# A graph-attention kernel: the setup stages divided anew between ScalarE, VectorE, GpSimd and TensorE

## What was changed

WqT and WkT are written as fp16 high parts (ScalarE, times 256) and low parts (VectorE), and G is made of three fp16 products instead of one in fp32. The row w2 (from Wq and the bias of the key) and its sum over features move from TensorE to VectorE and go through a small DRAM buffer to be spread over the partitions; u is folded as before. ScalarE normalises h (ReLU with scale and bias per row) and takes T out of PSUM; GpSimd computes the scale and bias and no longer works on whole tiles; VectorE makes the low part of T and the two products with linear_i and linear_j. Wq and Wk are loaded in halves. The row sums of group 0 come later. The loops over groups on VectorE, ScalarE, GpSimd and SyncE are unrolled.

```diff
-        wt = vraw[:, 0:2 * C * D].rearrange("p (m c n) -> p m c n", m=2, c=C)
+        wt = vraw[:, 0:2 * C * D].bitcast(f16).rearrange("p (m a c n) -> p m a c n", m=2, a=2, c=C)
...
-            load_w(0, wq)
-            with nc.allow_non_contiguous_dma(reason="a vector of D floats, a feature to a partition"):
-                sp.dma_start(bkcol[:, :], bk.rearrange("(c p) -> p c", p=P)).then_inc(bkcol_in, 16)
-            load_w(1, wk)
+            for m, w in enumerate((wq, wk)):
+                for a in range(2):
+                    cs = slice(a * C // 2, (a + 1) * C // 2)
+                    sp.dma_start(wraw[m][:, cs], w.rearrange("(c p) n -> p c n", p=P)[:, cs]).then_inc(wqk_in[m][a], 16)
             load_xg(0, 0)
...
+            def store_t(g):
                 sp.wait_ge(t_lo, C * g + C)
                 sp.dma_start(tt_dram[ds(g * Q, Q)].rearrange("t p n -> p t n"),
                              tst[:, :, :, :, :].rearrange("p q a c n -> p q (a c n)")).then_inc(t_out, 16)
 
+            transpose_h(0)
+            sp.wait_ge(w2_ok, 1)
+            with nc.allow_non_contiguous_dma(reason="a vector of D floats, a feature to a partition"):
+                sp.dma_start(w2_dram.rearrange("c p -> p c"), w2col[:, :]).then_inc(w2_out, 16)
+            sp.wait_ge(w2_out, 16)
+            sp.dma_start(w2b[:, :], w2_dram.rearrange("c p -> (c p)").partition_broadcast(P)).then_inc(w2_in, 16)
+            transpose_h(1)
+            reload_xg(2)
             for g in range(NG):
-                group(g, g % 2, g + 2 < NG, g + 4 < NG)
+                if g == 0:
+                    store_t(g)
+                if g + 3 < NG:
+                    reload_xg(g + 3)
+                if g + 2 < NG:
+                    transpose_h(g + 2)
+                if g > 0:
+                    store_t(g)
...
-            def t_low(g):
-
-                for c in range(C):
-                    pool.wait_ge(t_hi, C * g + c + 1)
-                    nc.gpsimd.tensor_tensor(
-                        tst[:, :, 1, c, :], ttmp[c % 2].rearrange("p (q n) -> p q n", q=Q),
-                        tst[:, :, 0, c, :], ALU.subtract).then_inc(t_lo, 1)
...
+            for g in range(NG):
+                pool.wait_ge(x_stats, g + 1)
+                step_n.inc(nc.gpsimd.tensor_scalar(rstd[:, :], mv[:, :, 1], EPS, None, op0=ALU.add))
+                step_n.inc(nc.gpsimd.tensor_scalar(nbias[:, :], mv[:, :, 0], -1.0, None, op0=ALU.mult))
+                settle()
+                step_n.inc(nc.gpsimd.tensor_tensor(rstd[:, :], rstd[:, :], mhalf[:, :], ALU.pow))
+                settle()
+                nc.gpsimd.tensor_tensor(nbias[:, :], nbias[:, :], rstd[:, :], ALU.mult).then_inc(rstd_ok, 1)
 
...
-            for n in range(C + C // 2):
+            for n in range(2 * C):
                 act.wait_ge(wt_mm, n + 1)
-                nc.scalar.activation(wt[:, n // C, n % C], wt_ps[n % 6][:, :], ACT.Copy).then_inc(wt_act, 1)
-
-            def h_high(g, par, q):
+                nc.scalar.activation(wt[:, n // C, 0, n % C], wt_ps[n][:, :], ACT.Copy, scale=W_UP).then_inc(wt_hi, 1)
+
+            def h_high(g, q):
+
+                act.wait_ge(rstd_ok, g + 1)
+                nc.scalar.activation(xg[:, g % 2, q], xg[:, g % 2, q], ACT.Relu, scale=rstd[:, q:q + 1],
+                                     bias=nbias[:, q:q + 1]).then_inc(h_ok, 1)
+                if g > 0:
+                    act.wait_ge(ht_in[q], 16 * g)
                 act.wait_ge(h_ok, Q * g + q + 1)
-                if not (isinstance(g, int) and g == 0):
-                    act.wait_ge(ht_in[q], 16 * g)
-                nc.scalar.activation(hs[:, q, 0], xg[:, par, q], ACT.Relu).then_inc(h_hi, 1)
+                nc.scalar.activation(hs[:, q, 0], xg[:, g % 2, q], ACT.Copy).then_inc(h_hi, 1)
 
             def g_high(c):
                 act.wait_ge(g_mm, c + 1)
-                nc.scalar.activation(gmat[:, 0, c], g_ps[c][:, :], ACT.Copy, scale=HALF * G_UP).then_inc(g_hi, 1)
+                nc.scalar.activation(gmat[:, 0, c], g_ps[c][:, :], ACT.Copy, scale=HALF * G_UP / (W_UP * W_UP))\
+                    .then_inc(g_hi, 1)
 
             def w_high(m, dst, done):
                 act.wait_ge(w_in[m], 16)
                 nc.scalar.activation(dst[:, 0], wraw[m], ACT.Copy, scale=W_UP).then_inc(done, 1)
 
...
-
+            def v_high(g, q):
+                act.wait_ge(v_mm, Q * g + q + 1)
+                nc.scalar.activation(v[:, Q * g + q, 0], v_ps[q][:, :], ACT.Copy, scale=V_UP / W_UP).then_inc(v_hi, 1)
+
+            def t_high(g, c):
+
+                act.wait_ge(t_mm, C * g + c + 1)
+                if g > 0 or c >= 2:
+                    act.wait_ge(t_lo, C * g + c - 1)
+                nc.scalar.activation(ttmp[c % 2], t_ps[c][:, :], ACT.Identity, scale=1.0 / G_UP, bias=u_half[:, c:c + 1])\
+                    .then_inc(t_tmp, 1)
+                if c == 0 and g > 0:
+                    act.wait_ge(t_out, 16 * g)
+                act.wait_ge(t_tmp, C * g + c + 1)
+                nc.scalar.activation(tst[:, :, 0, c, :], ttmp[c % 2].rearrange("p (q n) -> p q n", q=Q),
+                                     ACT.Copy).then_inc(t_hi, 1)
+
+            w_high(2, wvp, wv_hi)
             for q in range(Q):
-                h_high(0, 0, q)
-            w_high(2, wvp, wv_hi)
-            for c in range(C - 2):
+                h_high(0, q)
+            for c in range(C):
                 g_high(c)
             for q in range(Q):
-                h_high(1, 1, q)
-            for c in range(C - 2, C):
-                g_high(c)
+                v_high(0, q)
+                h_high(1, q)
             w_high(3, w1p, w1_hi)
...
+            act.wait_ge(u_ok, 1)
+            for c in range(C):
+                t_high(0, c)
+            for q in range(Q):
+                h_high(2, q)
+            for g in range(1, NG):
+                if g == C:
+                    act.wait_ge(wv_lo, 1)
+                    act.wait_ge(wij_ok, 1)
+                    act.wait_ge(w1_lo, 1)
+                for q in range(Q):
+                    v_high(g, q)
+                    if g + 2 < NG:
+                        h_high(g + 2, q)
+                for c in range(C):
+                    t_high(g, c)
...
-            def ln_apply(g, par, q):
-                if q == 0:
-                    dve.wait_ge(rstd_ok, g + 1)
-                nc.vector.tensor_scalar(xg[:, par, q], xg[:, par, q], mv[:, q, 0:1], rstd[:, q:q + 1],
-                                        op0=ALU.subtract, op1=ALU.mult).then_inc(h_ok, 1)
-
...
+            def r_of(g, q):
+
+                if g == 0 and q == 0:
+                    dve.wait_ge(w2_in, 16)
+                    dve.wait_ge(u_ok, 1)
+                else:
                     dve.wait_ge(xg_used, Q * g + q)
-                nc.vector.scalar_tensor_tensor(rtmp, xg[:, par, q], 0.0, w2b[:, :], ALU.max, ALU.mult,
...
-            def t_evict(g, c):
-                dve.wait_ge(t_mm, C * g + c + 1)
-                if not (isinstance(g, int) and g == 0 and c < 2):
-                    dve.wait_ge(t_lo, C * g + c - 1)
-                nc.vector.tensor_scalar(ttmp[c % 2], t_ps[c][:, :], 1.0 / G_UP, u_half[:, c:c + 1],
-                                        op0=ALU.mult, op1=ALU.add).then_inc(t_tmp, 1)
...
+            def t_low(g, c):
+                dve.wait_ge(t_hi, C * g + c + 1)
+                nc.vector.tensor_tensor(tst[:, :, 1, c, :], ttmp[c % 2].rearrange("p (q n) -> p q n", q=Q),
+                                        tst[:, :, 0, c, :], ALU.subtract).then_inc(t_lo, 1)
...
 
-                dve.wait_ge(w1lin_ok, n + 1)
+                dve.wait_ge(w_in[3], 16)
+                dve.wait_ge(lin_in, 16 * 2)
+                link(nc.vector.tensor_tensor(w1lin[n], wraw[3], linb[:, n].unsqueeze(1).broadcast_to([P, C, D]), ALU.mult))
+                settle()
...
+            def wt_low(n):
+                dve.wait_ge(wt_hi, n + 1)
+                nc.vector.scalar_tensor_tensor(wt[:, n // C, 1, n % C], wt_ps[n][:, :], W_UP, wt[:, n // C, 0, n % C],
+                                               ALU.mult, ALU.subtract).then_inc(wt_lo, 1)
+
+            def fold_row(w, row, col):
+
+                for c in range(C):
+                    link(nc.vector.scalar_tensor_tensor(rtmp, w[:, c], HALF, row, ALU.mult, ALU.mult,
+                                                        accum_out=col[:, c:c + 1]))
+                    settle()
+
+            for n in range(2 * C):
+                wt_low(n)
+            stats_of(0)
             dve.wait_ge(wv_hi, 1)
             split_low(2, wvp, wv_lo)
...
             for q in range(Q):
-                ln_apply(1, 1, q)
-            for c in range(C - 1):
+                h_low(0, q)
+            for c in range(C // 2):
                 g_low(c)
-            for q in range(Q):
-                h_low(1, 1, q)
-            g_low(C - 1)
-
             dve.wait_ge(b_rows_in, 16 * 2)
-            dve.wait_ge(xg_used, Q)
```

(208 more changed lines are left out.)

31 lines of the change are left out of this document (4 added, 27 removed).

## What the kernel has to compute

```python
# layer 0, h: (4096, 512), adj: (4096, 4096)
h = jnp.maximum(_layernorm(x, axis=-1), 0.0)
query = h @ Wq + bq
key = h @ Wk + bk
value = h @ Wv + bv
a = query @ key.T / sqrt(512) + adj + adj
x = x + softmax(a, axis=-1) @ value
# layer 1
h = jnp.maximum(_layernorm(x, axis=-1), 0.0)
wh = (h @ weight).reshape(n, 8, 64)
e = leaky_relu(awh_i[:, None] + awh_j[None]) + (1.0 - adj)[:, :, None] * -1e10
out = einsum('ijh,jhf->ihf', softmax(e, axis=1), wh)
x = x + out.reshape(n, 512)
```

## Baseline

| | before |
|---|---|
| median of 3 runs | 1683.84 us (1678.02 to 1685.09) |
| profiled execution, its own time | 1681.68 us |
| span in the trace | 1679.8 us |
| PE busy | 1631.6 us, 97% |
| DVE busy | 1029.7 us, 61% |
| ACT busy | 444.7 us, 26% |
| POOL busy | 171.9 us, 10% |
| mean granted TensorE clock | 0.988 |

### Its profile

The page is one execution under the profiler, slowest core; times in us unless marked ns, Lnnn a source line. Parts: engine busy times, 40 slices in busy tenths (PEclk is TensorE's granted clock), DMA queues, the critical chain, the costliest instruction groups (busy, mean ns, idle before and its releaser), DMA issues.

```text
span 1679.8 us, 24688 instructions
## 1 busy us (share of the span) xinstructions
PE 1631.6 (97%) x7473; PEld 735.8 (44%) x7473; DVE 1029.7 (61%) x2507; ACT 444.7 (26%) x975; POOL 171.9 (10%) x189
## 2 busy tenths in 40 slices
PE   7899999999999999999999999999999999999966
PEld 3344444444444444444444444444444444444421
DVE  6888576655655555556665665656665665555624
ACT  3133322222222222222222222222222222222304
POOL 2333300000000000000000000000000000000035
PEclk9999999999999999999999999999999999999977
DMA  7455465555555555555555555555555555555879
GB/s 238 125 157 135 127 163 125 125 127 120 120 121 121 121 120 124 124 131 131 131 131 125 125 125 125 121 129 131 125 125 126 118 121 120 123 119 111 230 190 333
DMA packets 414149, 232.52 MB, mean 138 GB/s; under 512 B 343968, under 2 KB 343968, under 8 KB 413984
## 3 DMA queue, kind: packets, MB, share of 16 engines
q1 hardware_dynamic: 411552, 223.69, 54.8%
q0 software_dynamic: 2560, 8.39, 1.6%
HBM read 115.08 MB, written 33.56 MB: 88 GB/s over the span
## 4 chain that ended last, share of the span: by engine, by line
PE 88%; DVE 5%; POOL 2%; issue 2%; DMA 1%; SPq 1%; ACT 0%; POOLq 0%; DVEq 0%; ACTq 0%
PE bank L1088 87%; POOL v L556 2%; DVE h1t L757 1%; DVE stats L734 1%; DVE rows L745 1%; DVE rows L750 1%; SPq L351 1%; DMA v<-in_L_gnn_Wk_dram 1%; DMA v<-wh_scratch,idx_all 0%; POOL rstd L512 0%; DVE wijf L807 0%; DMA wh_scratch<-whs 0%; DVE v L762 0%; DMA h1t<-h1s 0%; DVE h1t L843 0%
## 5 line engine op out<-in xcount | busy, mean ns | idle before, releaser
L1088 PE MATMUL bank<-v,work 128*128 128x512 f16 x3072 | 693.5, 379 | 0.0
L1088 PE MATMUL bank<-ht,tb 128*128 128x512 f16 x3072 | 693.1, 379 | 0.0
L1088 PEld LDWEIGHTS bank<-ht,tb 128*128 128x128 f16 x3072 | 300.6, 98 | 362.4
L1088 PEld LDWEIGHTS bank<-v,work 128*128 128x128 f16 x3072 | 300.5, 98 | 362.3 <-DMA work<-gmat 0.7
L936 DVE CUSTOM_DVE_ANT_0 rows<-bank,rows 128x512 f32<-128x512 f32 x256 | 174.6, 682 | 346.1 <-PE bank L1088 346.0
L633 ACT ACTIVATE rows<-rows,shift 128x512 f32<-128x512 f32 x256 | 181.4, 709 | 408.5 <-DVE shift L946 408.5
L874 DVE SCALAR_TENSOR_TENSOR gmat<-rows,gmat 128x512 f16<-128x512 f32 x256 | 195.6, 764 | 4.2 <-ACT gmat L667 4.2
L930 DVE MAX8 cm<-rows 128x8 f32<-128x512 f32 x256 | 175.6, 686 | 0.2 <-DVE r_all L869 0.2
L933 DVE FIND_INDEX8 ci<-cm,rows 128x8 uint32<-128x512 f32 x256 | 175.3, 685 | 0.0
L667 ACT ACTIVATE gmat<-rows 128x512 f16<-128x512 f32 x256 | 154.9, 616 | 15.6 <-DMA work<-gmat 13.2
L653 ACT ACTIVATE whs<-bank 128x512 f32<-128x512 f32 x32 | 19.1, 597 | 405.9 <-PE bank L1088 405.9
(11 more groups left out here) (100 smaller groups left out, 676.7 us busy)
## 6 DMA issues: line engine op xcount, KB each, us to landing
rows<-in_adj_dram SPq DMA_DIRECT2D x256, 256.0 KB, 3.1
rows<-in_x_dram SPq DMA_DIRECT2D x8, 1024.0 KB, 6.2
tt_scratch<-rows SPq DMA_DIRECT2D x8, 1024.0 KB, 5.2
tb<-tt_scratch SPq DMA_DIRECT2D x32, 256.0 KB, 2.6
xt<-in_x_dram SPq DMA_DIRECT2D x32, 256.0 KB, 3.0
out_dram<-x SPq DMA_DIRECT2D x32, 256.0 KB, 3.5
wh_scratch<-whs SPq DMA_DIRECT2D x31, 256.0 KB, 3.4
ht<-out_dram SPq DMA_DIRECT2D x15, 512.0 KB, 4.9
```

Of the source, the lines that this page charges most:

```text
L1088: ins = nc.tensor.matmul(dst, a, b, start=first and n == 0 and m == 0, stop=last and n == len(cs) - 1 and m == 2)
```

## Measured

The edit hardly moved the run time (-0.26%).

| | before | after |
|---|---|---|
| median of 20 runs each | 1682.35 us | 1677.33 us (1675.64 to 1679.63) |
| span in the trace | 1679.8 us | 1677.4 us |
| first V matmul starts | 31.96 us | 27.48 us |
| main phase starts | 207.8 us | 204.1 us |
| DVE busy | 1029.7 us | 1002.6 us |

The ratio of the times is 0.9974 (95% interval 0.9968 to 0.9981), so 4.4 us were gained (3.2 to 5.4 us). In the traces the main phase starts 3.7 us sooner; what follows it, which the change leaves alone, took 1472.0 us before and 1473.3 us after. In the eight traces of these kernels it lies between 1470.2 and 1473.7 us, so that part varies by up to 3.5 us from one execution to another. The traced execution after took 1679.20 us by its own time, near the slow end of its 20 runs.

The account below looks back on a forecast made before the run. Only the main phase's start, 207.8 us before, can move, with TensorE the steady-state limit. About 6 us sooner, 2 us more waiting and perhaps 2 us back from the clock dip: 6 us gained, 1678 us; range 1670 to 1687 us.

Parts of the forecast that it names:

- the normalising has a mean of 0.67 us a tile: Steady state: VectorE gives up normalising, 0.67 us a tile, and this relief pays nothing there.
- V starts about 6 us sooner: Setup on TensorE: after G, V waits for the transposes of h and starts about 6 us before 31.96 us.
- The three fp16 products for G: Setup on TensorE: 48 fp16 matmuls in an estimated 10 us replace the fp32 G of 13.9 us, done near 26 us.
- The waits: TensorE in the setup: some 6 us at the third group, 1 to 2 us in each of the next two; about 11 us.
- The way to slower that I named: Statistics, GpSimd, ScalarE's in-order queue: each group's V held some 2 us, the third 10 us or more; about 1694 us.
- the late row sums of group 0 and the reload of their buffer: Added on the path in the setup: both come later; no size of their own given.
- The steady state: TensorE stays the limit either way, so VectorE's relief pays nothing there.
- 48 in 10 us: Pace of TensorE's matmuls before the main phase: 768 for V and T take about 164 us.
- 2 us back from the dip in clock: TensorE before the main phase: perhaps 2 us regained from a short stretch of lower clock.

## Review

### Why the prediction came out right, and which of its steps did not

I forecast 1678 us, within 0.5% of before, and the kernel took 1677.33 us as the median of 20 runs, 4.4 us less than before by the ratio (0.9974, interval 0.9968 to 0.9981). The sum was near, but partly by luck: the largest gain that a run shows was not in it, and the gain that it counted on isn't where the time came from.

- **What was gained: VectorE is no longer blocked by GpSimd.** This is the main cause, about half of the gain, and the prediction did not have it: it counted the two products with linear_i and linear_j only as more work for VectorE. Before the change GpSimd's two products of 128x2048, 4.50 us each, held up one VectorE instruction each, for 4.87 and 4.72 us instead of about 0.7 and 0.5 us, and both lay on the path to the low parts of V that TensorE waits for. With these two products alone moved to VectorE, where they took 3.2 and 2.6 us, the old kernel's main phase starts at 205.8 us instead of 207.8 us, against 204.1 us with the whole change, and the ratio is 0.9986 (0.9977 to 0.9996). The sign stood in the rows before: the normalising has a mean of 0.67 us a tile, which I took as its cost, but that is one instruction of 4.72 us and 31 of about 0.54 us. The other half of the gain goes with the other moves; the row sums on VectorE fell from 1175 to 685 ns each when GpSimd's low parts of T, 1.3 us each, left as well, and TensorE's first matmul starts 1.9 us sooner (4.2 instead of 6.1 us) with Wq loaded in halves. Neither was run by itself, so the cause of this half is not shown. The Trainium skill says in "SBUF — State Buffer", section "SBUF: two separate sides", that VectorE and GpSimd share a pair of ports: of a GpSimd instruction and a VectorE one that runs in a two-port performance mode, or that has two SBUF inputs while GpSimd's reads SBUF, whichever starts first has the pair for its whole length, and the other fully blocks. The trace agrees: the VectorE instruction issued 0.2 us behind the product took 4.87 us, to 0.6 us past the product's end, and 0.69 us without it.
- **"V starts about 6 us sooner" measured 4.5 us** (27.5 against 32.0 us), and the step from there to the end time did not hold. G being done sooner pays nothing by itself in the traces: with 16 matmuls that nobody needs put ahead of G, V starts 1.6 us later, but the ratio is 0.9975 and the main phase starts at 203.3 us, as TensorE's wait at the third group shrinks from 4.8 to 2.5 us. I added a head start of one engine to a sum whose end is set by the others. It came out near because what the others gained was of like size, which is luck.
- **The three fp16 products for G**, which I counted as about 4 us saved, took 12.2 us against 13.9 us. The granted clock was 0.83 in the stretch of 10 to 20 us, behind a wait of 2.9 us for the eight low parts on VectorE; with the 16 unneeded matmuls in front, which took 5.2 us themselves, G took 10.4 us. Of the 4.1 us by which G is done sooner, 2.4 us are its earlier start. With one fp32 product instead, two traces show the main phase at 202.7 and 204.6 us against 204.1 us. Its times, ratios 0.9994 and 0.9983, are above those of the whole change by 1.5 to 3.4 us, which no trace explains; whether the fp16 form helps in executions that were not traced is open.
- **The waits: right in place and nearly in size.** I expected some 6 us at the third group and 1 to 2 us in each of the next two, which is 8 to 10 us and not the 11 us that I wrote. TensorE waited 0.9 us for the transposes ahead of the first V, 4.8 us at the third group's V, 1.5 us at the fourth and 0.5 and 1.5 us at the fifth, 9.2 us in all, against 9.1 us before. The start of T in the second group had come 11.6 us sooner than before (58.6 instead of 70.2 us); 3.7 us of this were left at the main phase. The way to slower that I named, 10 us or more at the third group and some 2 us in each, did not come.
- **What caused them.** Three things that stand ahead of V's low parts. First, the low part of W1 and the products with linear_i and linear_j, where VectorE has no time for them: moved two rounds later, they leave one wait of 0.8 us, the main phase starts 6.6 us sooner, at 197.5 us (about 1 us of it for another reason), and the kernel takes 1671.17 us (ratio to before 0.9942). Second, the normalising on ScalarE: two dependent passes make 1.4 us a tile (0.80 and 0.63 us, where I had counted 0.62 us for each), and VectorE sat idle for them and for GpSimd's scale and bias for 8.3 us in the setup; with the normalising back on VectorE, 1.9 us for four tiles, the main phase starts at 201.5 us and the kernel takes 1673.58 us (ratio 0.9952). Third, the late row sums of group 0 and the reload of their buffer, which I had named: w2 came back from DRAM 14 us after its store began, and VectorE stood idle for it and for the reload for 1.2 us in the kernel after. No run takes this part away.
- **The steady state.** I had written that the relief of VectorE pays nothing there, which held: from the sixth group on, 48 matmuls start every 10.36 us without a wait, in both kernels. At this pace V and T are 165.8 us of matmuls, not the 164 us that I wrote, and "48 in 10 us" would have made 160 us.
- **"2 us back from the dip in clock" did not come.** Before the change the dip lay in the stretch of 60 to 70 us (granted clock 0.83), and 36 matmuls of V took 9.1 us there instead of 7.8 us. It was not worth its 1.3 us, as TensorE waited again for VectorE in the next group (0.8 and 0.7 us). After the change the granted clock falls to 0.83 in the stretch of 70 to 80 us, behind TensorE's wait of 4.8 us, and 12 matmuls of V run slower there. It costs nothing: in the run with the 16 unneeded matmuls the clock stayed at 1.00 in that stretch, and T of the third group still started 12.0 us after V (73.13 to 85.14 us, against 73.86 to 85.87 us), since the second tile of V waits for the next low part either way.

The windows of 70 to 80 us, the kernel after and then the one with the 16 unneeded matmuls (us, busy PE, PEld, DVE, ACT, POOL, granted clock, DMA share, GB/s):

```profile
70.00:80.00 10.00, 6.13 (x21) 2.35 (x22) 6.29 (x17) 4.52 (x8) 1.70 (x4) 0.83 0.33 108
```

```profile
70.00:80.00 10.00, 6.05 (x29) 2.42 (x27) 6.29 (x16) 5.25 (x9) 1.70 (x4) 1.00 0.37 123
```

### What to carry to other kernels

In a pipeline over several engines, first find which row of work ends last at each group, and count only what enters or leaves that row; work taken from a busy engine can cost time if it makes a dependent pair on another engine that the first then waits for. Look for instructions of one form whose longest is several times the shortest: if GpSimd works on a whole tile at that moment, its cost is its own time plus VectorE's standstill. Work that nobody needs soon (here 12 us of weight preparation, asked for only much later) belongs in the groups where the limiting engine has no waits. When a gain is a few us, ask also whether the traced execution is a usual one before its trace is set against the median of the times.

### What the runs showed of the hardware that I had not expected

- A GpSimd product of 128x2048 in fp32, 4.50 us, stopped not only VectorE's instruction with two SBUF tensors as inputs (4.87 us) but also the subtract-and-multiply by row scalars with one (4.72 us instead of 0.55 us).
- It goes the other way round too: in the kernel before, GpSimd's subtraction for a low part of T, 1.3 us elsewhere, took 2.77 us where it began 0.8 us into a VectorE instruction of 2.57 us.
- Storing 2 KB of w2, a column of 4 floats in each of 128 partitions, to DRAM took 10.7 us to land (10.0 to 11.6 us in the six traces with this store); reading it back spread over the partitions, 256 KB, took 3.3 us (3.3 to 4.4 us).
